# Twelve matmuls of zeros ahead of TensorE's first real work, in a two-layer adaLN transformer kernel

### What is the reference?

```python
mod = (_silu(L0_c) @ L0_wmod).reshape(L0_c.shape[0], 6, 1, -1)
sa, ca, ga, sb, cb, gb = (mod[:, i] for i in range(6))
ga, gb = (sign(w) * maximum(abs(w), 0.25) for w in (ga, gb))   # sign(0) is 1
h = _layernorm(x) * (1 + ca) + sa
x = x + ga * differential_attention(h)       # 8 heads, causal, softmax(A1) - lam * softmax(A2)
h = _layernorm(x) * (1 + cb) + sb
x = x + gb * ffn_with_argmax_picked_block_weights(h)
mod = (_silu(L1_c) @ L1_wmod).reshape(...)   # again six parts, gates floored the same way
h = _layernorm(x) * (1 + ca) + sa
x = x + ga * causal_attention_with_rotary(h) # 16 heads of 64
h = _layernorm(x) * (1 + cb) + sb
x = x + gb * two_local_attention_layers(h)   # 8 heads of 64, window 64, each with a gated-GELU part
```

### What was edited?

TensorE no longer begins by waiting for the modulation's loads. It waits for GpSimd's constants, then runs twelve f32 matmuls of a 128x128 tile of zeros with 512 columns of zeros (both are the column `zero`, broadcast) into bank 7, and only then waits for the loads and goes on as before. Nothing reads what they write. The wait on the constants further down stays where it was.

```diff
         @block.tensor
         def _(pe):
 
+            pe.wait_ge(s_const, CONSTS)
+            for _ in range(12):
+                pe.matmul(ps[:, 7, :], zero[:, :].to_broadcast([P, P]), zero[:, :].to_broadcast([P, N]), start=True, stop=True)
             wait_loaded(pe, "mod")
             pe.wait_ge(s_silu, 4)
             for l in range(2):
```

### What did one profiled run look like?

The page is one execution under the profiler, slowest core; times in us unless marked ns, Lnnn a source line. Parts: engine busy times, 40 slices in busy tenths (PEclk is TensorE's granted clock), DMA queues, the critical chain, the costliest instruction groups (busy, mean ns, idle before and its releaser), DMA issues. The chain is left out here.

```text
span 754.4 us, 15891 instructions; the slowest of 8 cores (748.6 to 754.4 us)
## 1 busy us (share of the span) xinstructions
PE 594.6 (79%) x6260; PEld 399.1 (53%) x6260; DVE 472.5 (63%) x1077; ACT 388.6 (52%) x1116; POOL 167.2 (22%) x231
## 2 busy tenths in 40 slices
PE   2878899967867879899998997966878767786746
PEld 2545666645543455566565674554554445454533
DVE  2374777764976767567566567865783775585632
ACT  1335777843322344673663863635737726764622
POOL 0112121011016205105225000421431242241000
PEclk9989999988988989999999998996999997999997
DMA  8900000000000000000000000020020020020000
GB/s 217 311 4 2 1 3 2 2 1 1 2 0 1 0 1 1 2 3 1 2 2 0 2 2 1 1 50 1 2 50 1 1 50 1 2 50 1 16 1 14
DMA packets 6071, 15.19 MB, mean 20 GB/s; under 512 B 941, under 2 KB 3373, under 8 KB 5486
## 3 DMA queue, kind: packets, MB, share of 16 engines
q1 hardware_dynamic: 5998, 14.18, 6.7%
HBM read 9.99 MB, written 0.52 MB: 14 GB/s over the span
## 5 line engine op out<-in xcount | busy, mean ns | idle before, releaser
L845 ACT ACTIVATE s_probs<-ps,s_nm 128x384 f32<-128x384 f32 (+3 forms) x256 | 134.1, 532 | 67.1 <-DVE s_nm L1135 65.6
L1135 DVE TENSOR_REDUCE s_nm<-ps 128x1 f32<-128x384 f32 (+3 forms) x256 | 112.7, 481 | 46.9 <-PE ps L493 46.8
L489 PE MATMUL ps<-s_k,s_q 64*128 64x384 f32 (+3 forms) x512 | 101.7, 487 | 2.8 <-ACT s_q L905 1.5
L575 PE MATMUL ps<-s_turn,s_v 128*32 128x128 f32 (+1 forms) x1280 | 92.0, 282 | 13.6 <-DVE s_turn L1152 13.0
L1152 DVE COPY s_turn<-ps 128x512 f32<-128x512 f32 (+1 forms) x112 | 68.5, 611 | 52.1 <-PE ps L530 50.3
L530 PE MATMUL ps<-ident,s_probs 64*128 64x64 f32 x1536 | 73.3, 232 | 31.6 <-ACT s_probs L845 31.3
L530 PEld LDWEIGHTS ps<-ident,s_probs 64*128 64x128 f32 x1536 | 58.9, 141 | 63.5 <-issue 60.3
L865 ACT COPY s_turn<-ps 128x512 f32<-128x512 f32 (+1 forms) x112 | 58.9, 525 | 55.8 <-PE ps L530 55.3
L575 PEld LDWEIGHTS ps<-s_turn,s_v 128*32 128x32 f32 (+1 forms) x1280 | 67.4, 125 | 25.0 <-ACT s_turn L865 10.8
L1004 POOL COPY s_blank<-s_sums 128x512 f32<-128x512 f32 x32 | 19.6, 612 | 215.1 <-DVE s_sums L1100 215.1
L1015 POOL TENSOR_TENSOR s_o<-s_turn 128x256 f32<-128x256 f32 x64 | 48.8, 784 | 73.5 <-DVE s_turn L1192 73.4
(11 more groups left out here) (167 smaller groups left out, 1019.6 us busy)
## 6 DMA issues: line engine op xcount, KB each, us to landing
s_o<-s_v SPq DMA_DIRECT2D x4, 512.0 KB, 4.4
w1qkv<-in_w1qkv_dram SPq DMA_DIRECT2D x1, 1536.0 KB, 10.5
wqkv<-in_wqkv_dram SPq DMA_DIRECT2D x1, 1536.0 KB, 14.0
s_o<-s_v SPq DMA_DIRECT2D x4, 384.0 KB, 6.0
s_o<-in_wmod_dram SPq DMA_DIRECT2D x2, 384.0 KB, 5.5
gw<-in_gw_dram SPq DMA_DIRECT2D x1, 682.0 KB, 16.7
s_k<-in_masks_dram SPq DMA_DIRECT2D x1, 544.0 KB, 10.0
s_x<-in_x_dram SPq DMA_DIRECT2D x2, 256.0 KB, 10.2
```

The source lines that it names most:

```text
L489: pe.matmul(st.bank(e)[:, at:at + n], st.q[half, to_q, qt * P:(qt + 1) * P], st.k[half, tile, 0:n], start=True, stop=False)
L575: ins = pe.matmul(st.bank(2)[rows:rows + A.out, qt * P:(qt + 1) * P], v, part, start=(kt == 0), stop=(kt == qt))
L845: ins = act.activation(st.probs[:, 2 * (k % 2) + e, at:at + width], st.bank(e)[:, at:at + width], ACT.Exp, bias=st.nm[:, col:col + 1], sca ...
L1135: ins = dve.tensor_reduce(st.nm[:, col:col + 1], st.bank(e)[:, at:at + n], AX.X, ALU.max, negate=True)
```

### How fast was the old version?

| what | before |
|---|---|
| time, median of 3 runs | 759.88 us (757.26 to 768.5) |
| the profiled execution's own time | 756.24 us |
| its span on the slowest core (core 6) | 754.4 us |
| spans of the 8 cores | 748.6 to 754.4 us |
| PE busy, share of the span | 594.6 us, 79% |
| DVE busy | 472.5 us, 63% |
| ACT busy | 388.6 us, 52% |
| POOL busy | 167.2 us, 22% |
| mean granted TensorE clock, core 6 | 0.938 |
| first PE instruction | 9.06 us into the span |

### Did it help?

The edit cost 2.2% of the run time.

The changed kernel took 774.59 us (median of 6 runs, 773.34 to 786.18), the kernel before 757.43 us beside it. The ratio given for the two is 1.0224, with a 95% interval of 1.0189 to 1.026: slower, by about 2%. The interval lies on both sides of 2%, so whether the kernel is slower by more than that stays unclear. The ratios in this document compare the faster runs of each kernel alone, but in all six runs of the changed kernel two to six of the eight cores had a mean granted clock of 0.86 to 0.90, also in the two runs behind this ratio.

The account below looks back on a forecast made before the run. A serial chain in the opening, on a slow PE, sets the first attention's start: 2.3 us lost before the transposes, 0.5 and 2.5 given back, sum -0.7 (-1.5 to +2), little reaching the end; forecast 759.2 us, range 755 to 765.

Parts of the forecast that it names:

- The clock's later falls "come where they come": Beyond the opening: granted clock falls again, as at 0.57, out of the zeros' reach; no term in the sum.
- The zeros overrun the wait that they fill: Opening, TensorE: 24 passes from 1.1 us end at 14.4 to 15.5, not 9.06, overrunning by over 5 us.
- The product at full clock in 1.8 us, transposes at 18.0: Opening: modulation product 1.8 us instead of 3.54, ending near 16.5; transposes start near 18.0 instead of 15.71, 2.3 us lost.
- Transposes and projections give back 3.0 us: Opening, after the product: 0.5 us given back in the transposes, 2.5 in the eight passes of L757 and L760.
- A sum of -0.7 us: Opening's net effect, between -1.5 and +2 us; little need reach the end, as two streams share engines 700 us more.
- The forecast of 759.2 us: Whole kernel: predicted time, range 755 to 765; chance 0.97 within 2%, 0.01 faster and 0.02 slower by over 2%.
- The strongest way to the other side: Opening: zeros do not raise the clock, 24 passes end at 22.4 us, chain 13 us late, near 773 us.

### Why was the prediction wrong?

The measured time is 774.59 us, beside 757.43 for the kernel before. **Main cause.** In each of the six runs two to six cores had a low mean clock (0.86 to 0.90), and in the one that was profiled they were held at a granted clock of 0.81 through the first layer's real work. There core 4 was at 0.81 from 27 to 28 us until 177 to 178 us, but for short stretches at 0.50: in the 100 us from 60 on it completed 1178 PE instructions at a mean clock of 0.80, where a core of the same execution that was not held completed 1334 at 0.99. The slowest core reached the second layer at 242.9 us instead of 225.5, and ended at 772.6 instead of 754.4. The same program took 760.51 and 760.93 us in two later sets of runs, where at most one run in five had such cores, and on one further chip 759.95 to 761.05 us in six runs without them and 768.87 to 774.59 in six with them. So that clock is 14 us of the 17, and 3 to 4 us are the late start.

Is the clock the change's doing? Over all runs of the result and the experiments whose cores are on record, the twelve matmuls had at least two cores with a mean clock below 0.91 in 13 of 27, the kernel before in 4 of 45, six matmuls in 2 of 22, a kernel without zeros whose product was made equally late in 1 of 11, twelve matmuls of zeros on a 32x32 corner of the array in 1 of 5, and twenty-four full ones in 0 of 4. On one chip, side by side, it was 6 of 12 with twelve and 2 of 23 before, and these two were of another form, with four cores at 0.81 to 0.85 and over 800 us; the form of the result, two to four cores at 0.89 to 0.90, came there in none of the 23. So the twelve matmuls make the lower clock more frequent. How much differs from chip to chip or from one set of runs to the next, which the runs do not tell apart: 6 of 6, 0 of 4, 1 of 5 and 6 of 12 in four sets. What about the twelve does it was not shown, and the cause stays open. Lateness alone is unlikely (the equally late kernel had none of that form in 11 runs), but 11 runs do not rule it out. The plain load of the zeros is not supported either, since twice as many gave 0 of 4, on a chip where twelve gave 1 of 5.

The Trainium skill (TensorE: Matmul & The Clock Gate, section "Seeing it yourself") describes a peak-current limiter that takes a die to 13/16 of the clock (81.2%) when three of its cores run dense matmuls. By that rule the 0.81 here is this limiter; the trace agrees in the level (0.81) and in that it came under real data. It differs in that it held cores 0, 1, 4 and 5 and left 2, 3, 6 and 7 alone. The same page says that all-zero operands don't trip it. The trace agrees as far as it goes: there is no 0.81 while the zeros run, and it came 12 to 13 us after them. That runs which began with them had it more often is what the counts above show; by what path is open.

Point by point:

- **The clock's later falls "come where they come", and the range ended at 765.** This is the step that failed: what the change does to the clock beyond the opening stood in the sum as nothing, with no reason but that the falls were out of the zeros' reach. In the result it came to 14 us. The forecast priced only the two levels that it had read, 1.00 and 0.50, and took the stages beyond the opening as untouched. A third level was not in the trace of before at all. One run of the three before had taken 768.5 us against 757.26 and 759.88, which could have been a hint; its cores are not on record.
- **The zeros overrun the wait that they fill: 24 passes, 5.6 of them slow, ending at 14.4 to 15.5 us.** Right: the product began at 14.45 us (13.2 to 14.5 over the cores) instead of 9.06. Six matmuls ended in time and cost 0.08% (interval -0.02 to 0.18%) and, on another chip, 0.14% (0.03 to 0.25%): next to nothing, and no gain.
- **The product at full clock in 1.8 us, transposes at 18.0.** Right: 1.84 and 17.87 us.
- **Transposes and projections give back 3.0 us, since the clock stays up.** Wrong: they gave back 0.5 us on the slowest core and 1.0 in the mean of the eight (from the first transpose to the first matmul of the attention 9.8 us instead of 10.8). On the slowest core the six passes of the first projection took 4.79 us against 5.32, the transposes 1.09 against 1.08. PE was idle for 1.58 us after the product, and the granted clock was at 0.53 over 17 to 20 us. On four cores the transposes were still fast (0.63 us), but the clock was at 0.50 by the time their projections began. With six matmuls it had fallen as well, to 0.50 by 15 us on the slowest core.
- **A sum of -0.7 us, little of it to reach the end because two streams share the engines for 700 us.** Wrong in sign and in principle. In runs without cores below 0.91 the cost was 0.4 to 0.5% (3 to 4 us). It was reproduced without a single zero, by holding the product back until 12.5 us: 760.99 us, where the twelve matmuls took 760.93 on the same chip. And more lateness at the start reached the end in full: 9.5 us more cost 9.4 us (zeros on a 32x32 corner), 10.0 us more cost 9.9 (24 matmuls). Why the two streams do not absorb it was not tested; the second stream stands 36 us behind the first in every engine's program, and it is likely that it is pushed along. Where the 3 to 4 us arise can be read from the means over the eight cores, the kernel before against the changed one in its first repetition: the transposes begin 2.6 us later (17.2 against 14.6), the attention 1.4 (26.8 against 25.4), the second layer 2.9 (225.8 against 222.9), and the span is 3.3 us longer (755.6 against 752.2). So most is lost before the second layer, a part of it in the first layer behind the opening.
- **The forecast of 759.2 us, and what hides in it.** The 760.5 us of the runs without such cores lie near it by luck. The base, 759.88 us, was a median of three runs and too high: the medians of the next 13, 9 and 23 runs were 757.0, 757.1 and 757.4. With that base the sum of -0.7 gives about 756.5, and the measured cost has the other sign.
- **The strongest way to the other side: the zeros do not raise the clock, 773 us.** The time was nearly hit and the reason was not: they did raise it. But the runs show what that case costs, since zeros on a 32x32 corner never raised it in 20.7 us and took 769.94 us. The 13 us of lateness in it were counted at the end of the product; by the forecast's own step from the product to the transposes they would be about 12 at the transposes, and 12.3 were measured there in the mean of the cores (26.95 us against 14.63).

### What carries over to other kernels?

Filler work on an in-order engine must end before the wait that it fills; count its first passes at the slow clock, which here lasted 3 to 6 us, and cut what overruns, because here each further microsecond of a late opening chain was paid in full at the end. Filler also wins nothing if a gap behind it lets the clock fall before the work that was meant to gain: look for the next idle stretch before adding it (here it was down on half of the cores at the end of one of 1.6 us, and on the others by the end of the next one). And where all cores run dense work, look at every core's clock in several runs on more than one chip, before and after: here a change of 0.5% showed as 2.2%, as a lower clock came in every run of one set.

### What did the runs show of the hardware?

- A granted level of 0.81 on pairs of cores (0 and 1, 4 and 5), between 26 and 186 us, for 139 to 143 us in all, in one execution in which the other four cores kept to 1.00 and 0.50.
- PE busy without a break for 20.7 us with a 32x32 corner of the array never rose from the slow clock: 24 passes of 512 columns at 0.86 us each. With the full 128x128 and the same columns the passes came down to 0.43 us after 3.3 us on core 2 and 5.7 us on core 4.
- At the start of a span the column of the granted clock reads 1.00 until the first recorded fall, also where a pass takes 0.86 us: it reads 1.00 over 1 to 14 us and over 29 to 33 us in the run with zeros on the corner. There the duration of equal records tells the clock, not the column.
